# Splitting the first transfer and the first key products of a gated cross-attention block, and turning its weight branches round

**Profiler page.** How to read it: one execution, slowest core, us unless ns; L and a number is a source line. 1 busy time by engine, 2 the same in 40 slices (tenths; PEclk the granted TensorE clock), 3 DMA queues, 4 the chain that set the end, 5 groups by cost and what they waited for, 6 DMA issues and landing times.

```text
span 244.7 us, 3021 instructions; the slowest of 8 cores (243.1 to 244.7 us)
## 1 busy us (share of the span) xinstructions
PE 238.1 (97%) x1073; PEld 196.7 (80%) x1073; DVE 175.1 (72%) x280; ACT 116.3 (48%) x203; POOL 57.5 (23%) x74
## 2 busy tenths in 40 slices
PE   4999999999999999999999999999999999999995
PEld 2788888888888888888788888888888888888885
DVE  4437893897977789884497979698898699942111
ACT  3427546556523453261755797676676675000000
POOL 0200342005000000000699000955959000000000
PEclk9999999999999999999999999999999999999999
DMA  5995999997995000000000000000000980004121
GB/s 134 293 251 156 295 304 363 317 334 225 289 312 177 5 5 0 0 0 4 8 0 3 0 0 0 3 3 1 0 0 2 260 254 0 1 8 171 46 81 44
DMA packets 10250, 26.62 MB, mean 109 GB/s; under 512 B 856, under 2 KB 1248, under 8 KB 10224
## 3 DMA queue, kind: packets, MB, share of 16 engines
q1 hardware_dynamic: 7296, 16.26, 21.3%
q0 software_dynamic: 2928, 10.03, 14.5%
HBM read 24.19 MB, written 2.10 MB: 107 GB/s over the span
## 4 chain that ended last, share of the span: by engine, by line
PE 97%; DMA 1%; DVE 0%; issue 0%
PE banks L1352 8%; PE banks L1353 8%; PE acc L1353 7%; PE acc L1352 7%; PE acc L1149 6%; PE acc L1147 6%; PE acc L1148 6%; PE banks L1148 6%; PE banks L1149 6%; PE banks L1147 6%; PE banks L1431 4%; PE banks L1430 4%; PE acc L1431 3%; PE acc L1430 3%; PE acc L1278 1%; PE acc L1282 1%
## 5 line engine op out<-in xcount | busy, mean ns | idle before, releaser
L1431 PE MATMUL banks<-gate_up,value_hidden 128*128 128x512 f32 x48 | 18.7, 389 | 0.0
L478 POOL TENSOR_TENSOR staged<-turned 128x512 f32<-128x512 f32 x4 | 5.0, 1286 | 58.1 <-DVE turned L720 58.1
L994 DVE SCALAR_TENSOR_TENSOR rows<-acc,small,rows 128x512 f32<-128x512 f32 (+1 forms) x4 | 2.7, 684 | 15.6 <-PE acc L1431 13.5
L749 DVE TENSOR_REDUCE small<-gate_up 128x1 f32<-128x1536 f32 x8 | 13.6, 1739 | 0.0
L776 DVE BATCH_NORM_STATS2 bn<-rows 128x6 f32<-128x512 f32 x16 | 10.1, 683 | 4.1 <-DMA rows<-x_dram 4.0
L1147 PE MATMUL acc<-shared,key_query 128*128 128x512 f32 x32 | 12.7, 398 | 0.0
L1147 PE MATMUL acc<-value_hidden,key_query 128*128 128x512 f32 x32 | 12.6, 395 | 0.0
L1352 PE MATMUL acc<-turned,gate_up 128*128 128x512 f32 x32 | 12.6, 392 | 0.0
L1430 PE MATMUL banks<-gate_up,turned 128*128 128x512 f32 x32 | 12.5, 392 | 0.0
L1149 PE MATMUL acc<-shared,key_query 128*128 128x512 f32 x32 | 12.5, 391 | 0.0
L1149 PE MATMUL acc<-value_hidden,key_query 128*128 128x512 f32 x32 | 12.5, 390 | 0.0
(11 more groups left out here) (232 smaller groups left out, 718.3 us busy)
## 6 DMA issues: line engine op xcount, KB each, us to landing
mask_rows<-mask_t_dram SPq DMA_DIRECT2D x4, 1024.0 KB, 15.3
gate_up<-wu_t_dram POOLq DMA_DIRECT2D x4, 768.0 KB, 14.3
gate_up<-wg_t_dram POOLq DMA_DIRECT2D x4, 768.0 KB, 10.2
gate_up<-wd_t_dram POOLq DMA_DIRECT2D x4, 768.0 KB, 10.2
raw<-x_t_dram SPq DMA_DIRECT2D x2, 1024.0 KB, 12.1
rows<-x_dram SPq DMA_DIRECT2D x8, 256.0 KB, 13.9
out_dram<-rows SPq DMA_DIRECT2D x7, 256.0 KB, 2.1
rows<-first_in_dram SPq DMA_DIRECT2D x3, 512.0 KB, 8.8
```

The costliest lines, as they stand in the source:

```text
L478: pool.tensor_tensor(z0[:, i, :], z_hi[:, i, :].bitcast(f32), z_lo[:, i, :].bitcast(f32), ALU.add).then_inc(z0_ready, 1)
L749: nc.vector.tensor_reduce(weight_max[:, i:i + 1], gate_up_piece(gate_up_order[i])[1].bitcast(f32), AX.X, ALU.max, apply_absolute_value=Tru ...
L1431: last = mm(tile[:, :], hid_lo(b, c)[:, cols], down_again[c], start=False, stop=(c == HC - 1))
```

**Old kernel.**

| what | value |
|---|---|
| time, median of 3 runs | 246.86 us (246.34 to 253.28) |
| the profiled execution: its own time | 246.56 us |
| its span, slowest core | 244.7 us (cores 243.1 to 244.7) |
| PE busy | 238.1 us, 97% of the span |
| DVE busy | 175.1 us, 72% |
| ACT busy | 116.3 us, 48% |
| chain of work that ended last | PE 97%, DMA 1% |
| PE idle before its first product on loaded data | 1.8 us |
| transfers before the first product, by issue to landing | 3.3 us (320 KB), 3.0 us (192 KB) |

**Task.**

```python
x = x + tanh(g_xattn[0]) * xattn(layernorm(x), ctx, ctx, mask, Wq, Wk, Wv, bq, bk, bv)
x = x + tanh(g_ffn[0]) * ffn(layernorm(x), w_gate, w_up, w_down)

# xattn
qp = relu(q @ Wq + bq); kp = relu(k @ Wk + bk); vp = relu(v @ Wv + bv)
scores = relu(qp @ kp.T)
out = relu((scores / sqrt(512) + mask) @ vp)

# ffn
h = silu(x @ (w_gate / 127).T) * (x @ (w_up / 127).T)
out = h @ (w_down / 127).T
```

**Patch.** The columns of the first transfer are laid out anew by the host. The first transfer carries 256 columns of the key weights and 128 of the context (192 KB instead of 320 KB), the second the rest (320 KB instead of 192 KB). ACT makes the high parts of both key halves, DVE that of the context tile; the products of tile 0 are six on 256 columns instead of three on 512, in an order that follows the arrival of their operands. The two products on zeroed data now write the bank of tile 0, and tile 0 is added to that. Further on, the branch on the weight flag has ffn(False) first and ffn(True) behind it, on PE and on DVE; on DVE the work that followed the join now stands in both branches.

```diff
@@ sync
-                    sp.dma_start(pair(c)[:, 0:D + P], first_in[cols, 0:D + P]).then_inc(wk_ctx_loaded[c], 16)
-                    sp.dma_start(rows[:, 1, P:D], first_in[cols, D + P:2 * D]).then_inc(ctx_loaded, 16)
+                    sp.dma_start(pair(c)[:, 0:HALF_KEY + P], first_in[cols, 0:HALF_KEY + P]).then_inc(wk_ctx_loaded[c], 16)
+                    sp.dma_start(pair(c)[:, HALF_KEY + P:2 * D], first_in[cols, HALF_KEY + P:2 * D]).then_inc(ctx_loaded, 16)
@@ scalar
-                part = slice(0, D if c else D // 2)
-                nc.scalar.activation(wk_hi[:, c, part], rows[:, 2 * c, part], copy).then_inc(first_hi, 1)
...
                 else:
+                    nc.scalar.activation(wk_hi[:, 0, 0:HALF_KEY], first_key_half, copy).then_inc(first_hi, 1)
                     act.wait_ge(ctx_loaded, 16)
-                    nc.scalar.activation(ctx_hi[0][:, 0, P:D], rows[:, 1, P:D], copy).then_inc(ctx_more_hi_done, 1)
+                    nc.scalar.activation(wk_hi[:, 0, HALF_KEY:D], second_key_half, copy).then_inc(key_half_hi_done, 1)
+                    nc.scalar.activation(ctx_hi[0][:, 0, P:D], first_ctx_rest, copy).then_inc(ctx_more_hi_done, 1)
@@ vector
-            nc.vector.tensor_copy(wk_hi[:, 0, D // 2:D], rows[:, 0, D // 2:D]).then_inc(ctx_hi_done, 1)
-            nc.vector.tensor_copy(ctx_hi[0][:, 0, 0:P], rows[:, 1, 0:P]).then_inc(ctx_hi_done, 1)
-            dve.wait_ge(ctx_hi_done, 2)
+            nc.vector.tensor_copy(ctx_hi[0][:, 0, 0:P], first_ctx_tile).then_inc(ctx_hi_done, 1)
...
+                    dve.wait_ge(first_hi, 1)
+                    nc.vector.tensor_tensor(wk_lo[:, 0, 0:HALF_KEY], first_key_half, wk_hi[:, 0, 0:HALF_KEY].bitcast(f32), ALU.subtract) \
+                        .then_inc(key_half_split, 1)
...
+                    dve.wait_ge(key_half_hi_done, 1)
+                    nc.vector.tensor_tensor(wk_lo[:, 0, HALF_KEY:D], second_key_half, wk_hi[:, 0, HALF_KEY:D].bitcast(f32), ALU.subtract) \
+                        .then_inc(first_split, 1)
...
+            def hidden_rest():
+                hidden_lo(0, HC - 1, HC - 1)
...
-            with dve.If(dve.value_load(general[1][0:1, 0:1], min_val=0, max_val=1) == 1):
+            with dve.If(dve.value_load(general[1][0:1, 0:1], min_val=0, max_val=1) == 0):
+                ffn(False)
+                hidden_rest()
+            with dve.Else():
                 ffn(True)
-            with dve.Else():
-                ffn(False)
...
+                hidden_rest()
@@ tensor
             for n in range(WARM_UP):
-                mm(acc[n % TILES][:, :], turned[:, NT:NT + P], turned[:, 0:NT], start=True, stop=True)
+                mm(bank[0][:, :], turned[:, NT:NT + P], turned[:, 0:NT], start=(n == 0), stop=False)
...
+                left_hi, left_lo, key_half = ctx_hi[0][:, 0, 0:P], ctx_lo[0][:, 0, 0:P], slice(0, HALF_KEY)
+                pe.wait_ge(first_hi, first_hi_count(0))
+                pe.wait_ge(ctx_hi_done, 1)
+                mm(bank[0][:, key_half], left_hi, wk_hi[:, 0, key_half], start=False, stop=False)
+                pe.wait_ge(key_half_split, 1)
+                mm(bank[0][:, key_half], left_hi, wk_lo[:, 0, key_half], start=False, stop=False)
+                pe.wait_ge(ctx_tile_split, 1)
+                mm(bank[0][:, key_half], left_lo, wk_hi[:, 0, key_half], start=False, stop=False)
+                key_half = slice(HALF_KEY, D)
+                pe.wait_ge(key_half_hi_done, 1)
+                mm(bank[0][:, key_half], left_hi, wk_hi[:, 0, key_half], start=False, stop=False)
+                mm(bank[0][:, key_half], left_lo, wk_hi[:, 0, key_half], start=False, stop=False)
+                pe.wait_ge(first_split, 1)
+                mm(bank[0][:, key_half], left_hi, wk_lo[:, 0, key_half], start=False, stop=False)
+                pe.wait_ge(ctx_more_hi_done, 1)
+                for t in range(1, TILES):
...
-            with pe.If(weight_flag == 1):
+            with pe.If(weight_flag == 0):
+                ffn(False)
+            with pe.Else():
                 ffn(True)
-            with pe.Else():
-                ffn(False)
@@ host
+    def first_columns(keys, ctx):
+        top = [keys[:P, :D // 2], ctx[:P, :P], keys[:P, D // 2:], ctx[:P, P:]]
+        return np.concatenate([np.concatenate(top, axis=1), np.concatenate([keys[P:], ctx[P:]], axis=1)], axis=0)
```

More of the change, by code:

```diff
@@ L41, in build @@
     WARM_UP = 2
+    HALF_KEY = 256
     HB = HC // 2
@@ L126, in build @@
         rows = sb("rows", [P, KT, D])
+        first_flat = rows[:, 0:2, :].rearrange("p a n -> p (a n)")
+        first_key_half, first_ctx_tile = first_flat[:, 0:HALF_KEY], first_flat[:, HALF_KEY:HALF_KEY + P]
+        second_key_half, first_ctx_rest = first_flat[:, HALF_KEY + P:D + P], first_flat[:, D + P:2 * D]
         with nc.sbuf_tensor("hidden_more", [P, TILES * NT], f32r) as hidden_more:
@@ L168, in build @@
         ctx_more_hi_done, ctx_tile_split = sem("ctx_more_hi_done"), sem("ctx_tile_split")
+        key_half_hi_done, key_half_split = sem("key_half_hi_done"), sem("key_half_split")
         ctx1_hi_done, ctx1_split = sem("ctx1_hi_done"), sem("ctx1_split")
@@ L494, in _ @@
                 act.wait_ge(wk_ctx_loaded[c], 16)
-                part = slice(0, D if c else D // 2)
-                nc.scalar.activation(wk_hi[:, c, part], rows[:, 2 * c, part], copy).then_inc(first_hi, 1)
                 if c:
+                    nc.scalar.activation(wk_hi[:, c, :], rows[:, 2 * c, :], copy).then_inc(first_hi, 1)
                     nc.scalar.activation(ctx_hi[0][:, c, :], rows[:, 2 * c + 1, :], copy).then_inc(first_hi, 1)
                 else:
+                    nc.scalar.activation(wk_hi[:, 0, 0:HALF_KEY], first_key_half, copy).then_inc(first_hi, 1)
                     act.wait_ge(ctx_loaded, 16)
-                    nc.scalar.activation(ctx_hi[0][:, 0, P:D], rows[:, 1, P:D], copy).then_inc(ctx_more_hi_done, 1)
+                    nc.scalar.activation(wk_hi[:, 0, HALF_KEY:D], second_key_half, copy).then_inc(key_half_hi_done, 1)
+                    nc.scalar.activation(ctx_hi[0][:, 0, P:D], first_ctx_rest, copy).then_inc(ctx_more_hi_done, 1)
                 act.wait_ge(wv_loaded[c], 16)
@@ L842, in _ @@
             dve.wait_ge(wk_ctx_loaded[0], 16)
-            nc.vector.tensor_copy(wk_hi[:, 0, D // 2:D], rows[:, 0, D // 2:D]).then_inc(ctx_hi_done, 1)
-            nc.vector.tensor_copy(ctx_hi[0][:, 0, 0:P], rows[:, 1, 0:P]).then_inc(ctx_hi_done, 1)
-            dve.wait_ge(ctx_hi_done, 2)
+            nc.vector.tensor_copy(ctx_hi[0][:, 0, 0:P], first_ctx_tile).then_inc(ctx_hi_done, 1)
             for c in range(DC):
-                first(3 * c, rows[:, 2 * c, :], wk_hi[:, c, :], wk_lo[:, c, :])
                 if c:
+                    first(3 * c, rows[:, 2 * c, :], wk_hi[:, c, :], wk_lo[:, c, :])
                     first(3 * c + 1, rows[:, 2 * c + 1, :], ctx_hi[0][:, c, :], ctx_lo[0][:, c, :])
                 else:
-                    nc.vector.tensor_tensor(ctx_lo[0][:, 0, 0:P], rows[:, 1, 0:P], ctx_hi[0][:, 0, 0:P].bitcast(f32), ALU.subtract) \
+                    dve.wait_ge(first_hi, 1)
+                    nc.vector.tensor_tensor(wk_lo[:, 0, 0:HALF_KEY], first_key_half, wk_hi[:, 0, 0:HALF_KEY].bitcast(f32), ALU.subtract) \
+                        .then_inc(key_half_split, 1)
+                    dve.wait_ge(ctx_hi_done, 1)
+                    nc.vector.tensor_tensor(ctx_lo[0][:, 0, 0:P], first_ctx_tile, ctx_hi[0][:, 0, 0:P].bitcast(f32), ALU.subtract) \
                         .then_inc(ctx_tile_split, 1)
+                    dve.wait_ge(key_half_hi_done, 1)
+                    nc.vector.tensor_tensor(wk_lo[:, 0, HALF_KEY:D], second_key_half, wk_hi[:, 0, HALF_KEY:D].bitcast(f32), ALU.subtract) \
+                        .then_inc(first_split, 1)
                     dve.wait_ge(ctx_more_hi_done, 1)
-                    nc.vector.tensor_tensor(ctx_lo[0][:, 0, P:D], rows[:, 1, P:D], ctx_hi[0][:, 0, P:D].bitcast(f32), ALU.subtract) \
+                    nc.vector.tensor_tensor(ctx_lo[0][:, 0, P:D], first_ctx_rest, ctx_hi[0][:, 0, P:D].bitcast(f32), ALU.subtract) \
                         .then_inc(first_split, 1)
@@ L1107, in ffn @@
                     corner_hidden(3, c)
+            def hidden_rest():
+                hidden_lo(0, HC - 1, HC - 1)
+                for n in range(AGAIN_LOADS):
+                    check_down(n)
+                dve.wait_ge(down_checked, AGAIN_LOADS)
+                largest(2, weight_max[:, 2 * DC:2 * DC + AGAIN_LOADS])
+                for c in range(HB):
+                    hidden_lo(1, c, c)
+                set_down_flag()
+                for c in range(HB, HC):
+                    hidden_lo(1, c, c)
             dve.wait_ge(tg_ready, 1)
             dve.wait_ge(flag_set, 2)
-            with dve.If(dve.value_load(general[1][0:1, 0:1], min_val=0, max_val=1) == 1):
+            with dve.If(dve.value_load(general[1][0:1, 0:1], min_val=0, max_val=1) == 0):
```

(20 more changed lines are left out.)

**After the run.** New time over old: 1.0257, so slower.

The changed kernel took 252.88 us (median of 6 runs, 252.11 to 253.85) against 246.80 us before: 1.0257 times the time, 95% interval 1.0224 to 1.0291. The forecast was 246.1 us. In the profiled execution after (252.11 us) all eight spans are longer, 247.0 to 250.3 us against 243.1 to 244.7.

A forecast was written before the change was run, and what follows sets the result against it. PE, busy for 97% of the span, was taken as the bound, so only its standing or slow early pace counts. Gains of 0.4 us (start) and 0.3 us (branch) took 0.7 us off 246.86: about 246.1 us, range 245.2 to 246.9.

The forecast's parts named there:

- Turned round, this goes, but a jump at the end of that branch comes; I take a gain of 0.3 us.: At PE's feed-forward branch: the 0.48 us entry stand goes, a jump at the branch's end comes; net gain 0.3 us.
- the unfavourable case: Strongest way to the other side: pace change 3 us later, costing 1.4 us, exit jump costing what entry did; 247.7 us.
- Slow pace: At the start, PE's pace changes from 0.43 to 0.23 us a product at 10.4 us.
- With 192 KB sent first I estimate a landing 0.3 us earlier, and the first product at about 4.3 us.: At the start: smaller first transfer lands 0.3 us earlier, first product at about 4.3 us instead of 4.62.
- Half of the waiting to go, 0.3 us: In tile 0: PE waits 0.63 us for remaining key columns; 256-column pieces remove half, 0.3 us.
- the second tile starts 0.6 us earlier.: At the start, after tile 0: the second tile starts 0.6 us earlier, with nothing behind it late.
- When the pace changes: At the start: 0.6 us gained if the pace change moves with the work, 0.3 us if it stays; 0.4 us taken.
- The join that DVE meets later lies off the path.: Behind DVE's feed-forward branch: the join DVE meets later lies off the path; no term in the sum.

**Why the prediction was wrong.**

The kernel became slower by 6.1 us, 246.80 to 252.88 us, because PE, turned round to run the used branch first, jumps far at that branch's end, over the code of the other, and stands there for 3.56 us until it has instructions again, with 1.58 us of slow products behind. With PE's branch alone put back the changed kernel took 247.33 us. Point by point:

- *"Turned round, this goes, but a jump at the end of that branch comes; I take a gain of 0.3 us."* This is the step that failed: PE stood for 0.48 us at the entry of its feed-forward branch before, and the forecast left 0.2 us of that for the new jump at the exit. The first half held: the wait at the entry is gone from every core. But the jump at the exit costs 2.7 to 4.0 us of standing (3.56 us on the slowest core), not 0.2 us. No row stood behind the 0.2 us, and even the unfavourable case took the price of the entry jump for the exit, 0.5 us. The two places differ in two things. First, the transfers: at the entry the DMA engines were idle (busy for a share of 0.03 between 116 and 120 us), at the exit the down weights are loaded at 300 to 400 GB/s. With those loads cut to a third, and the DMA engines idle at the jump, the gap was 1.1 to 1.5 us instead of the 2.7 to 5.1 us of PE's turned branch with the full loads. Second, the work queued on PE: at the entry the instruction packet lay 2.1 to 2.5 us before the start of the last of 12 attention products on the four cores that waited, at the exit with idle DMA engines only 1.0 to 1.7 us before that of the last feed-forward product, and each time PE went on about 3 us after the packet. With the branch that is skipped left out of the program, so that the jump was short, there was no gap at all.
- *Slow pace.* The prediction considered PE's slow pace only at the start. A pause of 3.6 us on a busy PE brought it back in the middle of the kernel: granted clock 0.51 for 3.3 us, eight products at 0.43 us instead of 0.23, 1.58 us more. That was not in the sum. It doesn't follow every pause: after those of 1.1 to 1.5 us it didn't happen, and with PE's branch turned alone two cores that stood for 2.7 us had no slow product either.
- *"With 192 KB sent first I estimate a landing 0.3 us earlier, and the first product at about 4.3 us."* The product came at 4.31 us on the slowest core, against 4.62 before; the copies started 0.2 us earlier (3.84 against 4.04 us), and DVE has one copy fewer to make in front of the product. On the mean of the eight cores the first product came 0.5 us earlier.
- *"Half of the waiting to go, 0.3 us", "the second tile starts 0.6 us earlier."* Wrong: on the slowest core the second tile starts 0.84 us later, 7.17 against 6.33 us, and on the mean of the eight 0.25 us later. The forecast held the arrival of the second transfer constant; it grew from 192 to 320 KB and landed after 4.7 us instead of 3.0, and PE waited 0.77 us for it. On the mean it landed after 3.95 instead of 3.3 us. Both transfers together carry the same 512 KB, so why the last of it arrives 1.7 us later on this core is not shown; on two cores its first copy started by 4.5 us. Even there the shorter pieces saved nothing: on core 2, where it landed after 2.8 us, tile 0 took 1.69 us (3.73 to 5.42), against 1.71 us before. The waiting was also smaller than the 0.63 us of the forecast, which took the end of tile 0 from the chain, 6.54 us; by the timeline the second tile starts at 6.33 us, which leaves 0.42 us.
- *When the pace changes* (0.4 us, taken between two cases). The pace changes between 7.5 and 10.2 us on the cores of the kernel before and between 8.0 and 11.0 us on those of the changed one, a scatter larger than the term, so which case was right is not shown. With the start of the change alone the shortest execution was 247.34 us, so the gain of 0.4 us was not seen.
- *"The join that DVE meets later lies off the path."* Right: DVE's branch turned alone took 246.77 us.

**What to carry to other kernels.**

A branch has a jump on either side: turning it round moves the far jump from the entry to the exit, and what counts is which of the two places has work queued on the engine and idle DMA engines. Look there at the traffic and at the products in flight before you price it, and price a pause of several us on PE with the slow products that can follow. A jump over one instruction cost nothing here, so the length of the code that is skipped is what to cut. A transfer made smaller makes its neighbour larger: follow the last byte of the pair, not the first.

**What the runs showed of the hardware that was not expected.**

The granted clock does not show the slow pace of the start. Between 4.6 and 10.1 us of the kernel before it reads 1.00 (the third number from the end), while products are 0.43 us apart, the pace that goes with 0.51 in the changed kernel between 202.7 and 206 us:

```profile
4.60:10.10 5.50, 5.48 (x12) 4.09 (x13) 2.02 (x4) 1.38 (x3) 1.26 (x2) 1.00 0.86 248
```

An instruction fetch competes with data: with the loads of the down weights in flight the 0.02 MB instruction packet before the first down product came 2.5 us later, on the mean of eight cores, than with those loads cut to a third. From the packet to PE's next product it took 2.7 to 3.2 us in both cases.

DVE can stand for 5.4 us beside a row of POOL's instructions. In the run in which PE's branch was turned and its unused branch left out of the program, cores 0 and 3 run the same four operations of DVE, L816, beside the same additions of POOL. Core 3, DVE's timeline and the chain of waits:

```profile
126.53 9.12 DVE L816 TENSOR_SCALAR raw<-rows,moments 128x512 f32<-128x512 f32 x4
```

```profile
128.84 5.36 issue
134.20 1.45 DVE raw L816 x3
```

Core 0, DVE's timeline:

```profile
126.98 3.33 DVE L816 TENSOR_SCALAR raw<-rows,moments 128x512 f32<-128x512 f32 x4
```

POOL's timeline, core 3 first and core 0 below:

```profile
127.08 1.44 POOL L472 TENSOR_TENSOR query_w<-gate_up,query_w 128x256 fp32r<-128x256 f32 x2
128.47 1.44 POOL L464 TENSOR_TENSOR ffn_down<-gate_up 128x256 fp32r<-128x256 f32 x2
...
132.58 1.41 POOL L472 TENSOR_TENSOR ffn_down<-gate_up,ffn_down 128x256 fp32r<-128x256 f32 x2
```

```profile
127.35 1.80 POOL L472 TENSOR_TENSOR query_w<-gate_up,query_w 128x256 fp32r<-128x256 f32 x2
129.11 1.79 POOL L464 TENSOR_TENSOR ffn_down<-gate_up 128x256 fp32r<-128x256 f32 x2
```

Where DVE got its turn, POOL's pairs were stretched from 1.44 to 1.80 us; where it did not, POOL ran without a gap until 133.99 us and DVE went on at 134.20. PE then waited 4.6 us for DVE, and its granted clock fell to 0.50. The Trainium skill, "SBUF — State Buffer", section "SBUF: two separate sides", says that DVE, in a 2-port mode or with two inputs in SBUF, and GpSimd share one pair of ports under an exclusive lock, and that the loser blocks for the whole instruction. The stretched pairs agree with such a block; whether this DVE operation runs in a 2-port mode no trace here shows. Here DVE stood over a whole row of POOL's instructions and not over one, and no run took POOL's work away, so that POOL is the cause is argued from the timing and not tested.

Such a core spans 7 to 8 us more (252.7 against 244.5). Nine cores of four traces have the long wait of PE for DVE (3.9 to 4.6 us), and on all nine the four operations take 9.0 to 9.1 us; on all other cores of the eight traces they take 3.2 to 3.8 us. Of the kernel before itself none was traced, but cores that much longer appear, one to four at a time, in executions of every kernel whose DVE branch is as before. They appear in none of the eleven executions of the three kernels with DVE's branch turned (in the changed kernel, where every core has the gap at the exit, no span is above 252.1 us); beside the four of them with PE's branch put back, all seven of the kernel before had such a core. With DVE's branch turned the four operations start at 122.8 to 125.4 us instead of 125.3 to 128.2: the 2.7 us that DVE stood at the entry of its own branch, from about 118.1 to 120.7 us on the slowest core of the kernel before, are gone. Why the earlier start should keep the long wait away is not shown. So the part of the change on DVE may be worth keeping by itself; by itself it was run once, 246.77 us.
